# Two graph layers on eight cores: narrower first and second last column blocks

## What was changed

The column blocks are 512, seven of 1024, 512 and 558, ten instead of nine. A unit holds as many tiles as 2 x 1024 / width allows, four in the 512 blocks, so each unit of the first block takes a whole feature group, and the stages that make features come nearer to it. One own unit without a product stays in the first block (five before); the others go to later blocks. The four tiles of the first block have their own units in the second block, eight stand in each block after it, eight in the second last, and four in the last. Counts of chunks replace 2 x block wherever a semaphore counts them.

```diff
-        for t in range(0, full, per_chunk):
-            b, j = divmod(t // per_chunk, 2)
-            self.chunks.append((b, j, j * BANK, BANK, list(range(t, t + per_chunk))))
-        self.BLOCKS = len(self.chunks) // 2 + 1
+        left = full // per_chunk - 2
+        held_by_block = [1] + [2] * (left // 2) + [1] * (1 + left % 2)
+        t = 0
+        for b, held in enumerate(held_by_block):
+            for j in range(held):
+                self.chunks.append((b, j, j * BANK, BANK, list(range(t, t + per_chunk))))
+                t += per_chunk
+        assert t == full
+        self.BLOCKS = len(held_by_block) + 1
...
-            first = BANK if wide == self.WIDE else (wide + 2) // 4 * 2
-            self.BANKS.append([(0, first), (first, wide - first)])
+            first = BANK if wide % BANK == 0 else (wide + 2) // 4 * 2
+            self.BANKS.append([(0, first), (first, wide - first)] if wide > first else [(0, wide)])
...
-        for pos in (10, 28):
-            own_unit(0, pos, early.pop(0))
-        for pos in (16, 22, 34):
-            own_unit(0, pos, again.pop(0))
-        for b in range(1, last):
-            own_unit(b, 6 if b == 1 else 13, (early if b in (1, 3, 5) else again).pop(0))
-        for b in (2, 4, 6):
-            own_unit(b, 28, again.pop(0))
-        assert not early and not again
-        slots = [(1, pos) for pos in (9, 13, 17, 21, 25, 29, 33, 38)]
-        slots += [(b, pos) for b in range(2, last - 1) for pos in (5, 10, 15, 20, 25, 30, 35, 40)]
-        slots += [(last - 1, pos) for pos in (5, 10, 15, 19, 23, 27, 31, 35)]
-        slots += [(last, pos) for pos in (1, 3, 5, 7, 8, 9, 10, 11)]
+        for b, pos in ((2, 13), (3, 13), (4, 13), (5, 13), (6, 13)):
+            own_unit(b, pos, early.pop(0))
+        for b, pos in ((0, 16), (1, 4), (1, 35), (2, 28), (3, 28), (4, 28), (5, 28), (6, 28), (7, 13), (7, 28)):
+            own_unit(b, pos, again.pop(0))
+        assert not early and not again and last == 9
+        slots = [(1, pos) for pos in (9, 16, 23, 30)]
+        slots += [(b, pos) for b in range(2, last - 1) for pos in (5, 10, 15, 20, 25, 30, 35, 39)]
+        slots += [(last - 1, pos) for pos in (4, 7, 9, 11, 13, 15, 17, 19)]
+        slots += [(last, pos) for pos in (1, 4, 7, 10)]
...
-            most = 2 if b < last else 3
+            most = 2 * self.WIDE // self.WIDTH[b]
...
-            put("user", self.block_start[b] + 20, b)
-        put("w_centre", 24, 0)
-        put("own_user", self.block_start[last] + 14, 0)
+            put("user", self.block_start[b] + (20 if self.WIDTH[b] > self.BANK else 14), b)
+        put("w_centre", 18, 0)
+        put("own_user", done - 1, 0)
...
-        put("own_x_load", self.block_end[last - 1] + 8, 0)
+        put("own_x_load", self.block_end[last - 1] + 4, 0)
...
-            if o == 1:
-                at = dict(features=0, feat_bias=2, feat_high=3, feat_low=3)
-            else:
-                at = dict(features=max(x - 5, o - 1), feat_bias=x - 1, feat_high=x, feat_low=x)
+            bias = max(x - 2, 1 if o < 3 else 2)
+            at = dict(features=max(x - 3, 0), feat_bias=bias, feat_high=max(x - 1, 1), feat_low=max(x - 1, bias + 1))
...
-                if x == 1:
-                    load_items(1)
-                if x == 3:
-                    load_items(2)
+                if x in (1, 2):
+                    load_items(x)
...
-                            pool.wait_ge(y_ready, 2 * b)
-                        pool.dma_start(x_blk[:, 0:WIDE], x_t[:, pl.BLOCK_AT[b]:pl.BLOCK_AT[b] + WIDE]).then_inc(x_loaded, 16)
+                            pool.wait_ge(y_ready, pl.CHUNKS_BEFORE[b])
+                        wide = pl.WIDTH[b]
+                        pool.dma_start(x_blk[:, 0:wide], x_t[:, pl.BLOCK_AT[b]:pl.BLOCK_AT[b] + wide]).then_inc(x_loaded, 16)
...
-                                pe.wait_ge(sums_out, 2 * (b - 1) + j + 1)
+                                pe.wait_ge(sums_out, min(pl.CHUNKS_BEFORE[b - 1] + j + 1, pl.CHUNKS_BEFORE[b]))
```

More of the change, by code:

```diff
@@ L49, in __init__ @@
         self.CHUNKS = len(self.chunks)
-        self.BLOCK_AT = [self.TILE_AT[self.chunks[2 * b][4][0]] for b in range(self.BLOCKS)]
-        self.WIDTH = [self.chunks[2 * b][3] + self.chunks[2 * b + 1][3] for b in range(self.BLOCKS)]
+        self.CHUNKS_BEFORE = [sum(c[0] < b for c in self.chunks) for b in range(self.BLOCKS + 1)]
+        self.BLOCK_AT = [self.TILE_AT[self.chunks[self.CHUNKS_BEFORE[b]][4][0]] for b in range(self.BLOCKS)]
+        self.WIDTH = [sum(c[3] for c in self.chunks if c[0] == b) for b in range(self.BLOCKS)]
         self.BANKS = []
         for wide in self.WIDTH:
-            first = BANK if wide == self.WIDE else (wide + 2) // 4 * 2
-            self.BANKS.append([(0, first), (first, wide - first)])
+            first = BANK if wide % BANK == 0 else (wide + 2) // 4 * 2
+            self.BANKS.append([(0, first), (first, wide - first)] if wide > first else [(0, wide)])
         self.own_tiles = list(range(self.FIRST_OWN, self.TILES))
@@ L590, in _ @@
                         if b > 0:
-                            pool.wait_ge(y_ready, 2 * b)
-                        pool.dma_start(x_blk[:, 0:WIDE], x_t[:, pl.BLOCK_AT[b]:pl.BLOCK_AT[b] + WIDE]).then_inc(x_loaded, 16)
+                            pool.wait_ge(y_ready, pl.CHUNKS_BEFORE[b])
+                        wide = pl.WIDTH[b]
+                        pool.dma_start(x_blk[:, 0:wide], x_t[:, pl.BLOCK_AT[b]:pl.BLOCK_AT[b] + wide]).then_inc(x_loaded, 16)
                 for _ in pl.stage("own_x_load", x):
-                    pool.wait_ge(y_ready, 2 * LAST)
+                    pool.wait_ge(y_ready, pl.CHUNKS_BEFORE[LAST])
                     pool.dma_start(x_blk[:], x_t[:, pl.OTHERS:N]).then_inc(x_own_loaded, 16)
@@ L625, in _ @@
                 for n in pl.stage("sums", x):
-                    b, j = divmod(n, 2)
+                    b, j = pl.chunks[n][:2]
                     at, wide = pl.BANKS[b][j]
@@ L633, in _ @@
                     elif b > 0:
-                        act.wait_ge(msg_product, 2 * b)
+                        act.wait_ge(msg_product, pl.CHUNKS_BEFORE[b])
                     nc.scalar.activation(y_of(n)[:, at:at + wide], stream[j][:, 0:wide], ACT.Relu, bias=b_user_col[:]).then_inc(sums_out, 1)
@@ L648, in _ @@
                     act.wait_ge(applied, before)
-                    act.wait_ge(msg_product, 2 * LAST)
+                    act.wait_ge(msg_product, pl.CHUNKS_BEFORE[LAST])
                     for j in (2, 0, 1):
@@ L987, in _ @@
                 for n in pl.stage("turn", x):
-                    pe.wait_ge(y_ready, 2 * BLOCKS if n >= CHUNKS - 2 else n + 1)
+                    pe.wait_ge(y_ready, CHUNKS if n >= CHUNKS - 2 else n + 1)
                     if n == 0:
```

## What the kernel has to compute

```python
def _L0_gnn_ref(user_feat, item_feat, adj, W_item, b_item, W_user, b_user):
    h = item_feat @ W_item.T + b_item
    b = user_feat @ W_user.T + b_user
    return jax.nn.relu(adj @ h + b)

def _L1_gnn_ref(z, dist_matrix, W, B):
    msg = z @ W + B
    sens = jnp.exp(-(1.0 / dist_matrix - 1.0) ** 2 / (2.0 * 0.5 * 0.5))
    weights = jnp.where(dist_matrix < 1.0, sens, 0.0)
    return weights @ msg

x = _layernorm(x + _L0_gnn_ref(x, item_feat, adj, W_item, b_item, W_user, b_user), axis=-1)
x = _layernorm(x + _L1_gnn_ref(x, adj, L1_W, L1_B), axis=-1)
```

## The kernel as it stood

| | |
|---|---|
| time, median of 3 runs | 1370.81 us (1370.02 to 1371.09) |
| profiled execution, span | 1373.4 us (cores 1368.8 to 1373.4 us) |
| PE busy | 1326.8 us, 97% |
| DVE busy | 1144.0 us, 83% |
| ACT busy | 1074.8 us, 78% |
| DMA | 425.87 MB, mean 310 GB/s |
| chain that ended last | PE 78%, DMA 11%, DVE 5%, ACT 4%, issue 2% |
| units | 427 |

### Its profile

The page is one execution under the profiler, slowest core; times in us unless marked ns, Lnnn a source line. Parts: engine busy times, 40 slices in busy tenths (PEclk is TensorE's granted clock), DMA queues, the critical chain, the costliest instruction groups (busy, mean ns, idle before and its releaser), DMA issues.

```text
span 1373.4 us, 14917 instructions; the slowest of 8 cores (1368.8 to 1373.4 us)
## 1 busy us (share of the span) xinstructions
PE 1326.8 (97%) x5920; PEld 1040.9 (76%) x5920; DVE 1144.0 (83%) x996; ACT 1074.8 (78%) x795; POOL 23.3 (2%) x49
## 2 busy tenths in 40 slices
PE   6899989999999999999999999999999999989997
PEld 5678667777877777777777787777777877778784
DVE  4778789888888898788988898889888888889875
ACT  4566667887878887888788888888888778889974
POOL 1000000000000000000000000000000000000000
PEclk9999999999999999999999999999999999999999
DMA  9999999999999999999999999999999999998960
GB/s 281 319 316 332 307 331 311 335 318 322 332 319 323 321 331 310 322 334 332 334 332 318 335 331 318 332 332 335 334 311 312 331 327 329 319 302 252 302 200 19
DMA packets 68869, 425.87 MB, mean 310 GB/s; under 512 B 7918, under 2 KB 9808, under 8 KB 28864
## 3 DMA queue, kind: packets, MB, share of 16 engines
q1 hardware_dynamic: 63440, 406.07, 89.8%
q0 software_dynamic: 4784, 18.66, 4.7%
q10 hardware_dynamic: 576, 0.20, 0.1%
HBM read 421.05 MB, written 3.84 MB: 309 GB/s over the span
## 4 chain that ended last, share of the span: by engine, by line
PE 78%; DMA 11%; DVE 5%; ACT 4%; issue 2%; SPq 0%; DVEq 0%; ACTq 0%
PE stream L937 19%; PE stream L946 18%; PE stream L941 18%; DMA raw<-adj 11%; PE second_own L983 8%; PE first_own L946 2%; DVE low L866 2%; PE first_own L937 2%; ACT high L687 2%; PE first_own L941 2%; PE both_own L983 2%; PE spare L1006 1%; PE stream L960 1%; PE second_own L1038 1%; DVE weights L861 1%
## 5 line engine op out<-in xcount | busy, mean ns | idle before, releaser
L866 DVE TENSOR_TENSOR low<-raw,high 128x2048 fp32r<-128x2048 f32 (+2 forms) x427 | 885.1, 2083 | 191.9 <-ACT high L687 190.7
L687 ACT ACTIVATE high<-raw 128x2048 fp32r<-128x2048 f32 (+2 forms) x427 | 743.0, 1745 | 248.7 <-DMA raw<-adj 146.5
L937 PE MATMUL stream<-high,feat_high 128*128 128x512 f32 (+4 forms) x1422 | 389.5, 397 | 18.5 <-ACT high L687 10.1
L946 PE MATMUL stream<-low,feat_high 128*128 128x512 f32 (+4 forms) x1422 | 371.2, 384 | 7.4 <-DVE low L866 7.1
L941 PE MATMUL stream<-high,feat_low 128*128 128x512 f32 (+4 forms) x1422 | 368.6, 382 | 0.0
L937 PEld LDWEIGHTS stream<-high,feat_high 128*128 128x128 f32 (+2 forms) x1422 | 256.7, 191 | 74.6 <-ACT high L687 20.4
L946 PEld LDWEIGHTS stream<-low,feat_high 128*128 128x128 f32 (+2 forms) x1422 | 259.7, 190 | 67.4 <-DVE low L866 17.9
L941 PEld LDWEIGHTS stream<-high,feat_low 128*128 128x128 f32 (+2 forms) x1422 | 262.3, 190 | 52.5
L983 PE MATMUL second_own<-weights,msg 128*128 128x512 f32 x248 | 116.9, 594 | 0.0
L861 DVE SCALAR_TENSOR_TENSOR weights<-raw 128x1250 f32<-128x1250 f32 x66 | 96.0, 1454 | 0.0
L680 ACT ACTIVATE weights<-weights 128x1250 f32<-128x1250 f32 x69 | 85.1, 1234 | 1.1 <-DVE weights L861 0.9
(11 more groups left out here) (150 smaller groups left out, 643.5 us busy)
## 6 DMA issues: line engine op xcount, KB each, us to landing
raw<-adj SPq DMA_DIRECT2D x312, 1024.0 KB, 12.6
raw<-adj SPq DMA_DIRECT2D x78, 625.0 KB, 12.0
raw<-adj SPq DMA_DIRECT2D x25, 837.0 KB, 9.2
x_blk<-x_t POOLq DMA_DIRECT2D x8, 512.0 KB, 10.8
over<-adj POOLq DMA_DIRECT2D x6, 625.0 KB, 11.8
early_weights<-weights POOLq DMA_DIRECT2D x5, 625.0 KB, 11.0
raw<-early_weights SPq DMA_DIRECT2D x5, 625.0 KB, 4.2
y<-item_t POOLq DMA_DIRECT2D x10, 256.0 KB, 8.8
```

The costliest lines, as they stand in the source:

```text
L687: nc.scalar.activation(high[x % HALVES][0:rows, 0:cols], raw[x % RAW][0:rows, 0:cols], ACT.Copy).then_inc(high_ready, 1)
L866: nc.vector.tensor_tensor(low[x % RAW][0:rows, 0:cols], raw[x % RAW][0:rows, 0:cols], f32(high[x % HALVES][0:rows, 0:cols]), ALU.subtract) ...
L937: nc.tensor.matmul(acc, feat_high[0:TILE[t], t, :], move_high[0:TILE[t], i * wide_all + at:i * wide_all + at + wide], start=starts and i = ...
L946: last = nc.tensor.matmul(acc, feat_high[0:TILE[t], t, :], move_low[0:TILE[t], i * wide_all + at:i * wide_all + at + wide], start=False, s ...
```

## Measured

The kernel now needs 0.51% more time.

The changed kernel takes 1377.16 us (median of 4 runs, 1376.83 to 1379.46) against 1370.8 us for the kernel before; the ratio is 1.0051 with a 95% interval of 1.0039 to 1.0064. The forecast was 1363 us.

The account below looks back on a forecast made before the run. The prediction took TensorE to bound the middle and transfers the front, so gains could come only from the ends. Starvation -8, one more boundary +1 and the last block -1 made -8 us: 1363 us, range 1354 to 1373.

Parts of the forecast that it names:

- What bounds the front: First block: transfers hold up TensorE before and after; 31 MB at 315 GB/s plus 3 us, messages after 101 us.
- The sum of starvation: Front: TensorE starved 43 us in the old first block, 35 us in the new first two; 8 us less.
- The second block: Second block after the change: 46 MB in about 141 us at 325 GB/s, TensorE's work 132 us.
- The way named in which it could be slower: First block: item loads landing in 12 us or more cost 14 us in 20 units, about 1377 us; slower 0.15.
- The ends: One more block boundary costs about 1 us; four own units instead of eight in the last block gain 1 us.

## Afterwards

### Why the prediction was wrong

**The main cause.** Each unit of the first block needs features that are made a few units ahead: TensorE makes the product, VectorE adds the bias. The change moved the feature products from five units ahead of their use to three, and the bias adds from one unit ahead to two, so that an add now follows right on its product. That closed a loop: low half on VectorE, its product and the feature product on TensorE, bias add on VectorE, next low half. It takes 5.06 us per unit of the first block where the work of TensorE takes 3.63 us. Moving the feature products one unit earlier from the seventh group on, and nothing else, took the kernel from 1377.16 to 1357.86 us; putting the changed schedule of the feature work alone into the kernel before made that 15.4 us slower.

**What bounds the front.** The prediction said the first block was bound by transfers before and would stay so: 31 MB at 315 GB/s, sums out near 101 us. For the kernel before the traces bear it out (its chain has transfers of 21 us, and ScalarE waits 43 us for data in the first 137 us). Wrong after: no engine waited for a transfer between 30 and 110 us, the transfers' share fell to 0.77, and the sums left at 122.0 us. This is the step that failed: the pace of the front was worked out from bytes and from TensorE's work, and the order of the stages was never followed from engine to engine. That the sums leave at 101.8 us with the feature products one unit earlier is luck for the 101 us: there TensorE sets the pace (busy 62.7 us of the 65 from 30 to 95 us), and with 3.8 MB less to load the whole was only 1.1 us shorter. TensorE's work up to there had been put at 75 us; it was busy 83.0 us of the first 101.8.

The Trainium skill, Perfetto Trace Analysis, section Roofline, says that with matmul and memory utilization both low a kernel is bound by latency, by stalls or dependencies. The changed kernel from 30 to 110 us is of this kind, though its use is below the limit rather than low: TensorE busy 63.97 us of 80, transfer share 0.77. The Trainium skill, Perfetto Trace Analysis, section Optimization Strategy, says that the same gap repeating on the engine that should be saturated can mean too few buffers. The same gap of 1.1 to 1.2 us does repeat at each unit here, but with every buffer count as it was, one stage moved took it away.

**The sum of starvation, 8 us less.** The prediction took the time at which the sums leave and took TensorE's work off it: 178 - 135 = 43 us lost before, 242 - 207 = 35 us after. Measured, the second block's sums left at 256.2 us, so 49 us were lost in place of 35: the term of -8 us was about +6, and the kernel came out 6 to 7 us slower. The sum left out the loop, which cost 18 to 19 us (17.7 by ratios, 19.3 by medians). Its direction was right for the blocks as such: with the feature products one unit earlier the second block's sums left at 236.4 us, and the kernel is 10.7 us shorter than the one before (1357.86 against 1368.58 us beside it). Of this gain the idle time shows only a part. TensorE is idle 23.6 us of the first 300 instead of 27.8, and over the whole profiled executions, 13.2 us apart, it is idle 5.7 us less and busy 7.5 us less with the same 5920 matmuls; why these take less time isn't shown.

**The second block.** It was put at 141 us, bound by transfers at 325 GB/s, with TensorE's work at 132 us. Between the first and the second block's sums 134.3 us passed with the loop in the first block (121.98 to 256.24) and 134.5 us without it (101.85 to 236.39), so time lost in the first block isn't won back in the second. The work was right and the rate too low: without the loop TensorE was busy 132.4 us of these 134.5, while 338 GB/s were moved.

**The way named in which it could be slower.** It named a chain of item load, product, bias and halves, a time of 1377 us, and tied it to item loads that land in 12 us or more. They landed in 6.1 us (median, 30 to 110 us), and the loop that set the pace holds no load: it runs from one low half through its product, the feature product and the bias add to the next low half. So the 1377 us were met by luck: 0.7 us more per unit on a pitch of 4.2 us had been reckoned, and it was 1.4 us more than TensorE's 3.63 us. With the feature products one unit earlier one item load does stand in the chain: it took 8.0 us, and TensorE waited 0.5 us for it. The loop itself could be read from the diff and from four durations in the trace of the kernel before:

```profile
63.41 2.30 DVE low L866
...
65.76 1.21 PE stream L946 x4
...
32.85 0.89 PE spare L916 x8
...
61.33 0.68 DVE L727 TENSOR_TENSOR feat<-second_own,b_item_bc 128x512 f32<-128x512 f32 x1
```

These are the low half, its product when TensorE had waited for it, the features and the bias add. They add up to 5.1 us, above the 4.2 us per unit that the prediction itself had worked out.

**The ends.** One more boundary and fewer own units in the last block were put at +1 and -1 us. The 40 us stretch from 1290 us has 4.9 us idle, 4.1 before; no large term shows there. What the narrow second last block is worth by itself stays open: two narrow blocks at the front and a full second last one, with the feature products one unit earlier, gave 6.6 us in place of the 10.7.

### What to carry to other kernels

When a change moves stages against each other in engines that run in order, follow one value round: if engine A's next piece stands behind a step that needs something engine B makes only after A's present piece, the durations of that round add up, whatever buffers or rates allow. Compare that sum with the pitch that bytes and the busiest engine permit; if it is longer, place the producer one step earlier. When the trace after shows both TensorE and the transfers below their limit, look in the chain of waits for lines that come back at a constant distance.

### What the runs showed of the hardware that was not expected

The four matmuls that multiply the low half took 1.20 us in the chain when TensorE had just waited 1.15 us for them, and 0.91 us when it ran on without a wait (feature products one unit earlier), at a granted clock of 1.00 both times (2.4 GHz, 60 to 80 us). Per unit TensorE is then busy 5.07 - 1.15 = 3.92 us in place of 3.63 us, so by the profile the wait cost 0.29 us beyond its own length. The ends of matmuls are modelled in the profile, so how this cost divides between the wait and the restart isn't certain; that both together cost 5.07 - 3.63 = 1.44 us per unit is measured from start to start. With the feature products one unit earlier the transfers reached 338 GB/s from 110 to 300 us, where the kernel before moved 324 GB/s.
